# A fused adaLN, attention and mixture-of-experts kernel: the opening in another order

### Which function is being tuned?

```python
mod = (_silu(L0_c) @ L0_wmod).reshape(L0_c.shape[0], 6, 1, -1)
sa, ca, ga, sb, cb, gb = (mod[:, 0], mod[:, 1], mod[:, 2], mod[:, 3], mod[:, 4], mod[:, 5])
ga = (2 * (ga >= 0) - 1) * jnp.maximum(jnp.abs(ga), 0.25)
gb = (2 * (gb >= 0) - 1) * jnp.maximum(jnp.abs(gb), 0.25)
h = _layernorm(x, axis=-1) * (1 + ca) + sa
x = x + ga * _L0_attn_ref(h, L0_attn_Wqkv, L0_attn_Wout)     # 16 heads of 128, softmax
h = _layernorm(x, axis=-1) * (1 + cb) + sb
x = x + gb * _L0_ffn_ref(h, ...)                             # 64 experts, the best 8 of each token
```

### What was edited?

The number of dummy products before the first real work goes from 10 to 26. SyncE's queue no longer issues the condition (as row and as columns) and the shift weights: ScalarE's queue does, the columns first. On SyncE's queue the own tokens and the scale weights come first, then the first query weights, and only then the other token tiles; the gate weights move behind the weights of the second group. ScalarE applies Silu to one zero column ahead of any data. VectorE takes the other tokens' statistics behind the own tokens' `h_own`. On TensorE the shift products stand ahead of the own tokens' transposes, the first key product ahead of the other tokens' transposes, the second key product ahead of all scores of the first group, and the gate rows between those; ScalarE's and VectorE's parts follow that order.

```diff
-WARM = 10
+WARM = 26
...
+        silu_probe = sb(setup, "silu_probe", [P, 1])
...
-            sp.dma_start(cond_row[:], cond_row_in.broadcast_to([P, DIM])).then_inc(cond_row_loaded, 16)
             sp.dma_start(x_own[:], x_in[:, 0:DIM]).then_inc(x_own_loaded, 16)
             sp.dma_start(wmod_scale_a[:].rearrange("p c d -> p (c d)"), scale_a_in).then_inc(wmod_scale_loaded, 16)
+            load_wq(0)
             sp.dma_start(x_rest[:].rearrange("p t d -> p (t d)"), x_in[:, DIM:KT * DIM]).then_inc(x_rest_loaded, 16)
-            sp.dma_start(cond[:], cond_in).then_inc(cond_loaded, 16)
-            load_wmod(wmod_shift_a[:], SHIFT_A, SHIFT_A, wmod_shift_loaded)
-            sp.dma_start(wmod_gate_a[:].rearrange("p c d -> p (c d)"), wmod_in[GATE_A]).then_inc(wmod_gate_loaded, 16)
-            load_wq(0)
             load_wk(0)
             load_wqk(1)
+            sp.dma_start(wmod_gate_a[:].rearrange("p c d -> p (c d)"), wmod_in[GATE_A]).then_inc(wmod_gate_loaded, 16)
...
+            act.dma_start(cond[:], cond_in).then_inc(cond_loaded, 16)
+            act.dma_start(cond_row[:], cond_row_in.broadcast_to([P, DIM])).then_inc(cond_row_loaded, 16)
+            act.dma_start(wmod_shift_a[:].rearrange("p m c d -> p m (c d)"),
+                          wmod_in[SHIFT_A:SHIFT_A + 1].rearrange("m p n -> p m n")).then_inc(wmod_shift_loaded, 16)
+            act.wait_ge(zeros_ready, 1)
+            nc.scalar.activation(silu_probe[:], h_own[:, 0, 0:1], ACT.Silu)
...
             q_copy(0)
+            qk_high(0)
             for c in (1, 0):
                 act.wait_ge(xt_ready, c + 1)
...
-            qk_high(0)
             q_copy(1)
+            qk_high(1)
             act.wait_ge(xn_done, KT)
             nc.scalar.activation(xn_hi[:], xn[:], ACT.Copy).then_inc(xn_hi_done, 1)
-            for j in range(3):
+            for j in range(GH):
                 exponent(0, j)
-            qk_high(1)
-            exponent(0, 3)
...
-            dve.wait_ge(x_rest_loaded, 16)
-            token_stats(1, KT, rest)
-            token_variance(1, KT, 2)
...
+            dve.wait_ge(x_rest_loaded, 16)
+            token_stats(1, KT, rest)
+            token_variance(1, KT, 2)
             normalise(1, KT, 2, rest, own_norm)
+            qk_low(0)
...
-            qk_low(0)
+            qk_low(1)
             maximum(0, 0)
             maximum(0, 1)
             invert(0, 0)
             maximum(0, 2)
             invert(0, 1)
-            qk_low(1)
             maximum(0, 3)
...
+            pe.wait_ge(silu_c_done, 1)
+            columns(head_bank, wmod_shift_a, 1, wmod_shift_loaded, shift_a_ready)
             pe.wait_ge(xn_done, 1)
             for c in range(DC):
                 nc.tensor.transpose(bank[2 + c][:, 0:P], xn[:, 0, c * P:(c + 1) * P], ident[:]).then_inc(xt_own_ready, 1)
-            pe.wait_ge(silu_c_done, 1)
-            columns(head_bank, wmod_shift_a, 1, wmod_shift_loaded, shift_a_ready)
-            pe.wait_ge(wmod_gate_loaded, 16)
-            gate_rows(out_bank, wmod_gate_a[:])
             query(0)
+            query_key(0)
             pe.wait_ge(xn_done, KT)
             for c in range(DC):
                 for t in range(KT):
                     last = nc.tensor.transpose(bank[c][:, t * P:(t + 1) * P], xn[:, t, c * P:(c + 1) * P], ident[:])
                 last.then_inc(xt_ready, 1)
-            query_key(0)
             query(1)
-            for j in range(3):
+            query_key(1)
+            pe.wait_ge(wmod_gate_loaded, 16)
+            gate_rows(out_bank, wmod_gate_a[:])
+            for j in range(GH):
                 scores(0, j)
-            query_key(1)
-            scores(0, 3)
```

More of the change, by code:

```diff
@@ L284, in load_experts @@
                 sp.dma_start(raw[place][:].rearrange("p a b -> p (a b)"), experts_in[n]).then_inc(raw_loaded[place], 16)
-            def load_wmod(dst, first, last, loaded):
-                sp.dma_start(dst.rearrange("p m c d -> p m (c d)"), wmod_in[first:last + 1].rearrange("m p n -> p m n")).then_inc(loaded, 16)
-            sp.dma_start(cond_row[:], cond_row_in.broadcast_to([P, DIM])).then_inc(cond_row_loaded, 16)
             sp.dma_start(x_own[:], x_in[:, 0:DIM]).then_inc(x_own_loaded, 16)
             sp.dma_start(wmod_scale_a[:].rearrange("p c d -> p (c d)"), scale_a_in).then_inc(wmod_scale_loaded, 16)
+            load_wq(0)
             sp.dma_start(x_rest[:].rearrange("p t d -> p (t d)"), x_in[:, DIM:KT * DIM]).then_inc(x_rest_loaded, 16)
-            sp.dma_start(cond[:], cond_in).then_inc(cond_loaded, 16)
-            load_wmod(wmod_shift_a[:], SHIFT_A, SHIFT_A, wmod_shift_loaded)
-            sp.dma_start(wmod_gate_a[:].rearrange("p c d -> p (c d)"), wmod_in[GATE_A]).then_inc(wmod_gate_loaded, 16)
-            load_wq(0)
             load_wk(0)
             load_wqk(1)
+            sp.dma_start(wmod_gate_a[:].rearrange("p c d -> p (c d)"), wmod_in[GATE_A]).then_inc(wmod_gate_loaded, 16)
             sp.dma_start(router_w[:].rearrange("p c e -> p (c e)"), router_in).then_inc(router_loaded, 16)
@@ L311, in _ @@
             sp.wait_ge(pt_ready, GH * (HG - 1))
-            load_wmod(wmod_b[:], SHIFT_B, GATE_B, wmod_b_loaded)
+            sp.dma_start(wmod_b[:].rearrange("p m c d -> p m (c d)"),
+                         wmod_in[SHIFT_B:GATE_B + 1].rearrange("m p n -> p m n")).then_inc(wmod_b_loaded, 16)
             for n in range(SPLIT, EG):
```

### Where does the old version spend its time?

The page is one execution under the profiler, slowest core; times in us unless marked ns, Lnnn a source line. Parts: engine busy times, 40 slices in busy tenths (PEclk is TensorE's granted clock), DMA queues, the critical chain, the costliest instruction groups (busy, mean ns, idle before and its releaser), DMA issues.

```text
span 176.5 us, 3278 instructions; the slowest of 8 cores (173.4 to 176.5 us)
## 1 busy us (share of the span) xinstructions
PE 155.4 (88%) x952; PEld 140.3 (80%) x952; DVE 108.6 (62%) x224; ACT 94.9 (54%) x166; POOL 87.6 (50%) x60
## 2 busy tenths in 40 slices
PE   6319999999999999999999939999987988859992
PEld 6309988788898889988988929999986877749992
DVE  0064254696136620775241486999999999998352
ACT  0131367665747663677541535999977666603450
POOL 1011038536797999956894192004564444454440
PEclk9955799999999999999999999999999999996999
DMA  1999999960033070079980699992299920000000
GB/s 16 42 339 358 317 317 346 341 235 4 0 74 163 4 240 29 0 263 276 328 351 8 205 296 309 311 401 89 73 369 270 284 83 0 0 0 4 0 0 30
DMA packets 5744, 29.89 MB, mean 169 GB/s; under 512 B 736, under 2 KB 1248, under 8 KB 3168
## 3 DMA queue, kind: packets, MB, share of 16 engines
q1 hardware_dynamic: 5728, 29.69, 52.8%
HBM read 29.56 MB, written 0.13 MB: 168 GB/s over the span
## 4 chain that ended last, share of the span: by engine, by line
PE 63%; DVE 14%; issue 8%; DMA 5%; ACT 5%; POOL 2%; SPq 0%; DVEq 0%; ACTq 0%; POOLq 0%
DMA wmod_scale_a<-scale_a 5%; PE bank L1063 4%; PE bank L893 4%; PE bank L1072 4%; PE bank L1064 4%; PE bank L845 4%; DVE we_lo L762 4%; PE bank L810 4%; PE bank L812 3%; PE bank L811 3%; PE bank L1083 3%; PE bank L913 3%; PE bank L919 3%; PE bank L912 3%; PE bank L861 3%
## 5 line engine op out<-in xcount | busy, mean ns | idle before, releaser
L346 POOL TENSOR_TENSOR we_lo<-raw,we_hi 128x768 fp32r<-128x768 f32 x24 | 45.8, 1922 | 40.0 <-ACT we_hi L459 40.0
L459 ACT ACTIVATE we_hi<-raw 128x768 fp32r<-128x768 f32 x48 | 37.5, 846 | 1.3 <-PE bank L967 1.3
L762 DVE TENSOR_TENSOR we_lo<-raw,we_hi 128x768 fp32r<-128x768 f32 x24 | 32.8, 1368 | 0.0
L1063 PE MATMUL bank<-we_hi,h_hi 128*128 128x384 f32 x64 | 23.2, 362 | 1.7 <-ACT h_hi L527 1.7
L1064 PE MATMUL bank<-we_lo,h_hi 128*128 128x384 f32 x64 | 21.8, 340 | 0.0
L325 POOL TENSOR_TENSOR probs<-probs,row_inv 128x512 f32<-128x512 f32 x16 | 16.5, 1041 | 10.2 <-DVE row_inv L605 10.1
L538 ACT ACTIVATE ht_hi<-bank 128x384 fp32r<-128x384 f32 x16 | 7.9, 494 | 21.7 <-PE bank L1083 21.7
L1072 PE MATMUL bank<-we_hi,h_lo 128*128 128x384 f32 x64 | 16.6, 342 | 0.0
L775 DVE SCALAR_TENSOR_TENSOR hidden<-bank,kept,silu_g 128x96 f32<-128x96 f32 x64 | 15.7, 305 | 1.4 <-ACT silu_g L546 1.4
L609 DVE TENSOR_TENSOR pt_lo<-bank,pt_hi 128x512 fp32r<-128x512 f32 x16 | 10.7, 687 | 7.6 <-ACT pt_hi L422 7.6
L414 ACT ACTIVATE probs<-bank,neg_max 128x512 f32<-128x512 f32 x16 | 11.0, 688 | 7.5 <-DVE neg_max L600 7.5
(11 more groups left out here) (124 smaller groups left out, 328.6 us busy)
## 6 DMA issues: line engine op xcount, KB each, us to landing
raw<-experts SPq DMA_DIRECT2D x16, 1152.0 KB, 11.7
wqk<-wqk SPq DMA_DIRECT2D x8, 512.0 KB, 10.3
wvo<-wvo SPq DMA_DIRECT2D x4, 1024.0 KB, 11.7
wmod_b<-wmod SPq DMA_DIRECT2D x1, 768.0 KB, 9.0
x_rest<-x SPq DMA_DIRECT2D x1, 384.0 KB, 9.7
wmod_scale_a<-scale_a SPq DMA_DIRECT2D x1, 256.0 KB, 9.1
wmod_shift_a<-wmod SPq DMA_DIRECT2D x1, 256.0 KB, 9.4
wmod_gate_a<-wmod SPq DMA_DIRECT2D x1, 256.0 KB, 7.1
```

Source lines behind the costliest of these rows:

```text
L346: nc.gpsimd.tensor_tensor(we_lo[n % SPLIT][:, part, :], raw[raw_place(n)][:, part, :], we_hi[n % SPLIT][:, part, :].bitcast(F32), ALU.subt ...
L459: nc.scalar.activation(we_hi[n % SPLIT][:, part, :], raw[raw_place(n)][:, part, :], ACT.Copy).then_inc(we_hi_done[part], 1)
L762: nc.vector.tensor_tensor(we_lo[n % SPLIT][:, part, :], raw[raw_place(n)][:, part, :], we_hi[n % SPLIT][:, part, :].bitcast(F32), ALU.subt ...
L1063: nc.tensor.matmul(bank_cols, h2_hi[:, c, :], we_hi[n % SPLIT][:, part, cols], start=(c == 0), stop=False)
```

### How long did it take before?

| | before |
|---|---|
| time, median of 3 runs | 177.81 us (177.73 to 177.93) |
| span of the profiled execution, slowest core (core 1) | 176.5 us |
| spans of the 8 cores | 173.4 to 176.5 us |
| mean granted TensorE clock, cores of die 0 / die 1 | 0.961 / 0.964 |
| TensorE busy | 155.4 us, 88% of the span |
| VectorE, ScalarE, GpSimd busy | 108.6, 94.9, 87.6 us |
| read from memory | 29.56 MB |

### What was expected?

The prediction took a chain from the first loads to the first scores as the bound. Some 4 us of savings, not all on the path, became 2.9 us less at the first head's transposes: 174.9 us, range 173.6 to 176.6.

### Faster or slower?

The kernel now needs 2.8% more time.

The change makes the kernel slower: 182.96 us (median of 4 runs, 181.62 to 183.5) against 177.78 us. The ratio is 1.0276 with an interval of 1.0229 to 1.0324, about 4.9 us. The ratios of this document leave out executions in which one die ran at a lower clock or that took over 1.5% more than the kernel's quickest, so they are not quite the quotients of the medians. The prediction, 174.9 us, had the wrong sign.

A forecast was written before the change was run, and what follows sets the result against it.

The forecast's parts named there:

- the first score block at 23.4 us: On TensorE, the first score block was to start near 23.4 us instead of 24.62, all four blocks then in a row.
- The dummy products were to bridge the hole: Before TensorE's first transposes, 26 dummy products were to hold the clock: 3.3 us at 0.58 become about 1.9 us.
- The other tokens were to be normalised at about 17 us: Other three token tiles normalised at about 17 us (before 16.72), then an estimated 6.4 us of work to the first scores.
- The gate rows, 1.92 us on the path of before, were to come off it: In the opening's chain of waits, 1.92 us of gate-row products were to move behind the second key product.
- The earlier scale load and table load were to shorten the chain: Opening: scale load (landing at 11.08 us) one issue earlier, ScalarE's table load (at 8.33 us) ahead of the data.
- From the first score block to the first transposes of probabilities, 6.1 us: First head's softmax done some 6 us after the first score block starts; its transposes start near 29.5 instead of 32.41 us.
- What is moved at the scores reaches the end: After the first score block TensorE is nearly always busy, so time saved there should reach the end: 2.9 us less.
- The way to the other side: Clock falls during waits for first query copy and token tiles; stage up to scores at half speed: 178.8 us; slower 0.06.

### Why was the prediction wrong?

**Main cause.** The forecast had the first score block at 23.4 us; on the mean core it started at 29.1 us, against 23.2 in the kernel before. TensorE's new order takes the work out of the places where it waits for ScalarE's copies, and puts a key product on the path to the first scores. Put alone on the kernel before, with ScalarE's and VectorE's parts of it, it cost 2.15% (1.72 to 2.58%), where the whole change costs 2.76%. The profiled executions add up on the mean core: from the start of the first query product to the first score block the changed kernel needs 13.8 us instead of 7.7. Of this, 2.1 us more lie between a query product and the key product that waits for its copy, 1.5 us are a slower first query and first key product (3.64 and 2.88 us instead of 3.03 and 2.02), 1.9 us are the second key product and 0.7 us the gate rows, both now ahead of the scores. Behind the first score block 1.4 us come back, and the first query starts 0.2 us earlier; that leaves the 4.5 us. Two parts of the order were tried by themselves:
- The first key product came directly behind the first query product, which it has to wait for: query, copy to SBUF, key product. TensorE stood still for 0.84 us there and then ran the key product at half clock. With the other tokens' transposes put back into that hole (and VectorE's statistics of these tokens back to their old place), the loss was 1.19% (0.60 to 1.78%) instead of 2.15%, and the key product took 1.95 to 2.22 us on all 8 cores instead of 3.7 on 7 of 8. The two were measured on different chips, each against the kernel before on its own chip.
- The second key product came ahead of all score blocks. Alone, this cost 0.80% (0.38 to 1.22%): 1.00 us of waiting for the second query copy, and 2 us of key product ahead of the first score block, of which only 1.4 came back behind it.

The gate rows' and the shift products' new places weren't isolated; the difference of those two numbers, 0.4%, is inside the intervals.

**The dummy products were to bridge the hole, with the first query at full clock (3.3 us down to 1.9).** This step failed first. They ended at 8.85 us on core 2, since their rate rises on the way: there 19 of the 52 instruction records (two for each product) ran from 1.5 to 4.9 us and 36 from there to 8.8, counting those that straddle. The shift products had to wait until 12.47 for their weights. The clock fell between them, and the first query took 3.75 us, more than the 3.28 of before on its slowest core. With 42 dummy products in place of 26 in the changed kernel, which reach to 12.46 us on core 1, the key product took 2.02 us on all cores of the profiled execution, the first query 2.02 on 5 of 8, and the first transposes of probabilities started 2.1 us earlier than with 26, still 2.4 us later than before. So by these two traces a full clock is worth 2.1 of the 4.5 us, and the order with its waits the rest. By time it is less sure: the loss was 0.82% (0 to 1.64%), but by two of eight executions alone; five others took 181.01 to 182.44 us. And 26 dummy products alone, in the kernel before, made it 0.51% slower (0.23 to 0.79%): holes were left (one of 2.53 us on core 0, two of 1.22 and 1.13 us on core 1), the clock fell later and came back later, and the first query product took 3.43 instead of 3.03 us on the mean core.

The Trainium skill, "TensorE: Matmul & The Clock Gate", section "Loop structure matters more than you think", says that a long wait for a load lets TensorE go to the low clock, while a copy out of PSUM with the next products following at once doesn't. The trace agrees on the first: on core 2 of the changed kernel the granted clock fell in the 3.62 us of waiting for the shift weights, from 1.00 ahead of 9 us to 0.50 behind 12 us. Of the second this kernel is another case, since its next product waits for the copy. With 42 dummy products TensorE on core 1 kept its clock over holes of 0.76 and 0.84 us. On a TensorE still at half clock, a 0.84 us hole of that kind went with a key product at half speed on 7 of 8 cores with the new order alone and on 4 of 8 in the changed kernel; filled, the product was at about full speed on all 8.

**The other tokens were to be normalised at about 17 us, and the first score block to follow 6.4 us later, at 23.4.** The 6.4 us were nearly right: on core 0 it took 6.57 us from the transposes to the first score block (21.82 to 28.39). The start was mis-sized. The normalisation was done at 19.06 us on core 2. The load didn't set this: it was issued at 2.42 us and took 11.3 us, so it had landed by 13.7. VectorE took the statistics only at 15.13 us, since in its new order they stand behind `h_own`, which waits for the shift products. From the start of `h_own` to the normalised tokens it took 4.3 us; in before, where only the normalisation itself stood behind it, 1.4 us (15.35 to 16.72 us on core 1). With the new order on the old loads a core whose `h_own` started at 14.80 us, as here, was done at 19.06 us too. And TensorE wasn't free then: the transposes stood behind the first key product in its order and started at 23.68. The mean core started them at 22.5. The sum took the time at which the data were ready and left out what TensorE had in front of them: the wait for a query copy and a key product at half clock.

**The gate rows, 1.92 us on the path of before, were to come off it.** With the new order on the old loads the first query started at 15.6 us on the mean core, 15.5 before: on 4 of the 8 cores it waited for its own weights, 1.24 to 2.71 us. There the gate rows had run in time in which something else was waited for. In the changed kernel, where the query weights are early, it started at 15.3 us. Ahead of the scores the gate rows take 0.7 us.

**The earlier scale load and table load were to shorten the chain.** They did not. The scale weights landed at 8.2 instead of 11.1 us on the slowest core of each trace, and the table was loaded at 2.52 instead of 8.33 us. But the condition's row landed at 9.4 instead of 8.3 us, so its Silu started at 9.46 us (9.62 in before) after 5.45 us of waiting, and the shift weights became the first piece of the chain. They were issued 1.4 us earlier (1.97 instead of 3.38 us) and landed 0.7 us later on the mean core (12.4 instead of 11.7 us: 10.4 instead of 8.3 us from issue to landing). The list of loads of the slowest core of after, up to 14 us:

```profile
x_rest<-x SPq DMA_DIRECT2D x1, 384.0 KB, 11.3
wmod_scale_a<-scale_a SPq DMA_DIRECT2D x1, 256.0 KB, 6.7
wmod_shift_a<-wmod ACTq DMA_DIRECT2D x1, 256.0 KB, 10.4
...
x_own<-x SPq DMA_DIRECT2D x1, 128.0 KB, 2.8
cond_row_sb<-cond_row ACTq DMA_DIRECT2D x1, 128.0 KB, 7.9
```

The last figure of a line is the time from issue to landing. A second queue brought no more bandwidth, 145 GB/s over the first 12 us on the mean core against 152 before: by the sizes of the loads, 1,665 KB (own tokens, scale, first query weights, other tokens, condition, shift) were now issued by 2.9 us, against 896 KB before. The Trainium skill, "DMA: Bandwidth & Descriptors", section "Issuing engines are not separate DMA queues", says that loads issued by ScalarE and SyncE run on the same 16 DMA engines and that issuing from both saves only the issuing time; the trace agrees, with 10.4 us to landing on ScalarE's queue. The cost of the loads by themselves was not isolated. With the new loads, 26 dummy products and the gate rows in their new place, but the order of the first group as before, the kernel was 1.67% slower (1.18 to 2.17%), and its shift products started at 13.9 us on the mean core, its first query 1.2 us later than before.

**From the first score block to the first transposes of probabilities, 6.1 us.** Nearly right: 6.40 us on core 0, and 6.39 on core 2. But this is what a row of four score blocks with nothing between them costs. Before it was 7.8 us with the second key product's 1.95 us inside, so that product cost only 1.4 us there, where the prediction had counted on 1.7, and ahead of the scores it costs its full length and a wait of 1.00 us for the second query copy.

**What is moved at the scores reaches the end.** Right, with the other sign: 4.5 us later at the first transposes of probabilities, 3.4 us longer in the mean span.

**The way to the other side** that the prediction named, half clock in the stage up to the scores, happened in part: the first query and, on 4 of 8 cores, the first key product ran at half clock, and the second of each at full. Its price, 178.8 us, was too low, because it was put on top of a path that TensorE's order didn't allow, and it named the wait for the first copy but had no term for it.

What stays open: the three executions of after that weren't profiled took 182.62 to 183.5 us; their opening can't be seen, and the last 1 us of the 4.9 us of loss is only in them. Later shift weights are one possible cause, as the same loads landed late enough in another traced kernel to start the shift products at 13.9 instead of 12.5 us; that isn't shown. Nor do the parts add up: the order alone cost 2.15%, and the rest of the change, with the order of the first group as before, 1.67%, against 2.76% for both.

### What carries over to other kernels?

In a chain of product, copy and product on one engine's queue, put independent work between the two products; directly behind its producer was the worse of the two places tried for the consumer. Before moving work off the path, look at what it was filling: the transposes and the three score blocks each ran while a copy was waited for, and the gate rows, on half of the cores, while a load was; in their new places they were paid for. When a time is forecast for a piece of TensorE's work, take the later of "its data are ready" and "what stands before it in the order is done". And dummy products paid here only where they reached to the first real product: 16 more that left a hole cost 0.51%.

### What was not expected of the hardware?

The granted clock of the trace is not always to be trusted. With the new order alone on the kernel before, core 3 shows a granted clock of 1.00 from 16 to 24 us:

```profile
16.00:20.00 4.00, 3.29 (x16) 2.99 (x15) 1.74 (x8) 0.60 (x1) 0.86 (x1) 1.00 1.02 344
20.00:24.00 4.00, 3.88 (x18) 3.91 (x19) 0.69 (x1) 0.62 (x2) 0.00 (x0) 1.00 0.99 353
```

But in those windows lie two products of 3.75 us each, from 15.53 and from 20.12 us, and the counts, 16 and 18 records, are those of core 2 of the changed kernel at a granted 0.50. Cores 2 and 7 of that execution show the same. The duration of a known group (the 16 records of a query or key product: 1.95 to 2.02 us at full clock, 3.75 at half) is the better witness. The Trainium skill, "TensorE: Matmul & The Clock Gate", section "Seeing it yourself", calls the clock's trace events unreliable at times; this trace agrees. The dummy products show it too: on core 2 of the changed kernel all of them are granted 1.00, but 19 records ran in the first 3.4 us and 36 in the 3.9 us behind them.
